# Attention, routing and experts on one core: VectorE's order in the attention step, with the sum of places between the reciprocal and o_n and the last gate instructions in the next step

## The chip, the cores and the metric

The kernel runs on one core of a Trainium2 chip. The metric is the time of one execution in microseconds on the device; it is given as the median of several runs. A profiled execution gives the trace: for each engine when each instruction ran and what released it. TensorE multiplies matrices (its weight loads have a row of their own, PEld), VectorE (DVE), ScalarE (ACT) and GpSimd (POOL) work on elements, and SyncE (SP) issues most of the DMAs.

## The reference

Cross attention with 16 heads for 32 batch rows of 100 tokens against 361 keys, and then a mixture of 16 experts with the two best chosen and a fixed capacity; cut to what matters here:

```python
x = x + attention(layernorm(x), ctx, ctx, ...)          # softmax(q k^T) v, heads joined, Wo
x2d = layernorm(x).reshape(tokens, d)
logits = x2d @ router_w.T + router_b
vals, idx = top_k(logits, 2)
gates = softmax(vals, axis=-1)
oh = (idx.reshape(-1)[:, None] == arange(E)[None, :])
pos = take_along_axis(cumsum(oh, axis=0) - 1, flat_e[:, None], axis=1)[:, 0]   # place in the expert's queue
kept = pos < capacity
denom = sum(gates * kept2, axis=-1, keepdims=True)
gates = where(kept2, gates / (denom + 1e-09), 0.0)
slot = flat_e * capacity + pos
...                                                     # experts on packed rows, gathered back with the gates
x = x + out
```

## The kernel before

The first part of the program goes through the 32 batch rows in a software pipeline. Every engine has a list of work for one step, and the pieces of a step belong to different batch rows: the table LAG says how many steps behind the first piece each stage is. Steps 0 to 7 and the last ones are written out; the 24 between run in a loop of three steps. Within an engine the order is the order in which the code is written; between engines there are semaphores only. The second part, the experts, starts when the first is done and is touched by the change in two lines only.

One step on TensorE: the 16 products of queries and keys for the maxima (`peak`, L868, one per head, into three PSUM banks, so that product h waits for maximum h−3, and product 2 for maximum 0); the transpose of the 16 maxima (`turn_peaks`, L876); twelve score products (L848, numbered 0 to 11, of which 9 to 11 belong to the row before and come first); the products with the values (L891); and between them the smaller products, which share the two PSUM banks `turn0` and `turn1`. Each bank has a fixed round of readers. On `turn1` the round is: normalised x turned, xn2 turned, queries, second half of the keys, `places`, `o_n` turned, output product. So the transposes of `o_n` (L815) wait for `on`, when `o_n` is written, and for `places`, when the product that was in the bank before is read.

VectorE takes in a step the 16 maxima (L656), the statistics of two layer norms, the two best experts (`choose`, L671 to L677), the reciprocal of the softmax sums and `o_n` (L755, L757), and the routing: `places` adds the running count of each expert to the count of this row (L685), `place_of` picks the place of the chosen experts (L688), `pos` sums it (L690). `gate_row` and `gate_part` form slot, spill and weights; `gate_total`, `gate_inverse` and `gate_share` (L716 to L730) end in `scatter_row` and in the gate in `tag`.

GpSimd takes normalisations, the low parts `q_hl` (L494), `ctx_l` (L498) and `k_l` (L502) of the split operands, and, at the stage `gate` (L485 and L488), `hold` and the two scatter DMAs of `tag` by `scatter_row`. It waits there for the event `gate`. SyncE issues 24 DMAs a step: the copy of the turned maxima (written by ScalarE as `neg_max_t`) into a row of `q_stack` (L325), which score product 0 needs; ten copies for the second half of one batch row's stacked queries and keys; loads; and ten copies for the first half of the next row, the last two of which (L354) wait until the first four have landed.

Of the kernel before, what the change touches and what calls it, by code (L numbers as in the profile page):

```python
# [69 lines left out]
def build(nc, x, ctx_t, wq_t, bq, wk_t, bk, wv_t, bv, wo_t, bo, router_t, router_b, w1, b1, w2, b2, sums):  # L70
# [17 lines left out]
    with stack:  # L88
# [110 lines left out]
        def ps(name, shape):  # L199
# [22 lines left out]
            "mv2 xn2 pv_out d1_ps on d2_ps ont d3_ps x1 xn2t_ps xn2t lg_ps lg top8_at chosen "  # L222
            "pf_ps places pos ge slot spilled to_row rstd2 weight part total inverse gate max_ps max_t").split()}
        for t in range(KD):
# [73 lines left out]
        with nc.Block() as block:  # L298
# [129 lines left out]
            def _(pool):  # L428
# [43 lines left out]
                def step(st):  # L472
# [8 lines left out]
                    if st.has("gate"):  # L481
                        b = st.buf("gate")
                        st.after("to_row", "gate")
                        st.after("gate", "gate")
                        nc.gpsimd.tensor_tensor(hold[:, b:b + 1], hold[:, 3:4], hold[:, 4:5], ALU.add)  # L485
                        for k in range(2):
                            pool.wait_ge(s_zero, 32)
                            nc.gpsimd.indirect_dma_start(  # L488
                                tag_table, bass.IndirectOffsetOnAxis(ap=scatter_row[b][:, k:k + 1].bitcast(U32), axis=0),
                                tag[b][:, k, :], None).then_inc(s_scatter[b], 16)  # L490
# [134 lines left out]
            def _(dve):  # L625
# [53 lines left out]

                def count(st):  # L680
                    if st.has("route"):

                        b = st.buf("route")
                        st.after("pf_ps", "route")
                        nc.vector.tensor_tensor(places[b][:], turn[1][0:TOK, 0:2 * EXPERTS].rearrange("p (n e) -> p n e", n=2),  # L685
                                                places[(b - 1) % NB][:, 1:2, :].to_broadcast([TOK, 2, EXPERTS]), ALU.add).then_inc(S["places"], 1)
                        st.after("places", "route")
                        nc.vector.tensor_tensor(place_of[b][:], chosen[b][:], places[b][:, 0:1, :].to_broadcast([TOK, 2, EXPERTS]), ALU.mult)  # L688
                        dve.drain()
                        nc.vector.tensor_reduce(pos[b][:], place_of[b][:], AXIS_X, ALU.add).then_inc(S["pos"], 1)  # L690

                def gate_row(st):

                    if st.has("route"):
                        b = st.buf("route")
                        at = top8_at[b][:, 0:2]
                        nc.vector.scalar_tensor_tensor(spill[b][:], at, float(TOKENS - CAPACITY), slots_no[:], ALU.mult, ALU.add)
                        st.after("pos", "route")
                        nc.vector.scalar_tensor_tensor(slot[b][:], at, float(CAPACITY), pos[b][:], ALU.mult, ALU.add).then_inc(S["slot"], 1)
                        st.after("slot", "route")  # L700
                        nc.vector.scalar_tensor_tensor(spill_on[b][:], pos[b][:], float(CAPACITY), spill[b][:], ALU.is_ge, ALU.mult).then_inc(S["spilled"], 1)
                        st.after("ge", "route")
                        nc.vector.scalar_tensor_tensor(weight[b][:], pos[b][:], float(CAPACITY), ratio[b][:], ALU.is_lt, ALU.mult).then_inc(S["weight"], 1)
                        nc.vector.tensor_tensor(tag[b][:, :, 1:2], tag[b][:, :, 1:2], step_no[:].unsqueeze(2), ALU.add)

                def gate_part(st):
                    if st.has("route"):
                        b = st.buf("route")
                        st.after("weight", "route")
                        nc.vector.scalar_tensor_tensor(part_sum[b][:], ratio[b][:, 1:2], 1e-9, weight[b][:, 0:1], ALU.mult, ALU.add).then_inc(S["part"], 1)  # L710

                def gate_total(st):
                    if st.has("route"):
                        b = st.buf("route")
                        st.after("spilled", "route")
                        nc.vector.tensor_tensor(scatter_row[b][:], slot[b][:], spill_on[b][:], ALU.add).then_inc(S["to_row"], 1)  # L716
                        st.after("part", "route")
                        nc.vector.scalar_tensor_tensor(weight_sum[b][:], weight[b][:, 1:2], 1e-9, part_sum[b][:], ALU.add, ALU.add).then_inc(S["total"], 1)

                def gate_inverse(st):  # L720
                    if st.has("route"):
                        b = st.buf("route")
                        st.after("total", "route")
                        nc.vector.reciprocal(weight_inv[b][:], weight_sum[b][:]).then_inc(S["inverse"], 1)

                def gate_share(st):
                    if st.has("route"):
                        b = st.buf("route")
                        st.after("inverse", "route")
                        nc.vector.tensor_tensor(tag[b][:, :, 0:1], weight[b][:].unsqueeze(2),  # L730
                                                weight_inv[b][:].unsqueeze(1).to_broadcast([TOK, 2, 1]), ALU.mult).then_inc(S["gate"], 1)

                def step(st):
# [3 lines left out]
                    peak(st, 2)  # L737
                    peak(st, 3)
                    peak(st, 4)
                    peak(st, 5)  # L740
                    peak(st, 6)
# [8 lines left out]
                    if st.has("output"):  # L750
# [3 lines left out]
                        heads = turn[0][0:TOK, 0:HEADS * TILE_V].rearrange("p (h c) -> p h c", h=HEADS)  # L754
                        nc.vector.reciprocal(inv_sum[b][:].unsqueeze(2), heads[:, :, DH:DH + 1])  # L755
                        dve.drain()
                        nc.vector.tensor_tensor(o_n[b][:].rearrange("p (h d) -> p h d", h=HEADS), heads[:, :, 0:DH],  # L757
                                                inv_sum[b][:].unsqueeze(2).to_broadcast([TOK, HEADS, DH]), ALU.mult).then_inc(S["on"], 1)
                    peak(st, 10)
                    count(st)  # L760
# [23 lines left out]
                    peak(st, 15)  # L784
                    gate_total(st)
                    gate_inverse(st)
                    gate_share(st)
                    if st.i is None and st.base < 2:

# [259 lines left out]
        s_spare = sem("spare_rows")  # L1049
        for n in "rows_ps0 rows_ps1 rows_h0 rows_h1 rows_l0 rows_l1 spare token index index_seen token_seen zeroed".split():  # L1050
            T[n] = sem("x_" + n)
# [55 lines left out]
        with nc.Block() as block:  # L1107
# [260 lines left out]
            def _(pool):  # L1368
# [37 lines left out]
                for b in range(NB):  # L1406
                    pool.wait_ge(s_stored[b], 16 * len(range(b, BATCH, NB)))
                nc.gpsimd.memset(rows_out[0][:], 0.0).then_inc(T["zeroed"], 1)
                for ahead in range(2):
                    gather_rows(Expert(pool, ahead - 1, None, {}))  # L1410
                pool.wait_ge(T["zeroed"], 1)
                pool.dma_start(sums[1 + TOKENS:, :].rearrange("(t r) d -> r t d", r=ROWS), rows_out[0][:]).then_inc(s_spare, 16)
# [41 lines left out]
```

## Time and profile before

| what | us |
| --- | --- |
| median of 3 runs | 1033.47 |
| lowest and highest of them | 1033.26, 1039.06 |
| the profiled execution's own time | 1038.96 |
| its span, first to last instruction | 1037.2 |
| busy in the span: TensorE, VectorE, ScalarE, GpSimd | 924.9, 672.7, 591.4, 623.1 |

The profile counts busy time over the whole span, with both parts of the program and their ends in it. What the attention steps wait for is read from a stretch in which nothing else runs; 130 to 580 us is such a stretch. An idle time stands in brackets behind an instruction, with the engine and line that ended it. Instructions of one line that follow one another are merged (x2). The name `turn` stands for both banks, `xn` for the two normalised inputs; `top` and `x_all` are `top8` and `x1_all`.

### The profile page before, as it was taken

The numbers are of one execution on the slowest core, as the hardware profiler recorded it, in microseconds if no ns is written. First come the engines' busy times: TensorE is split into PE (matmuls) and PEld (weight loads), VectorE is DVE, ScalarE is ACT, GpSimd is POOL, SyncE is SP. The second block draws the span as 40 slices with busy tenths as digits, with TensorE's granted clock in tenths as the row PEclk, the third lists the DMA queues.
The fourth block names the chain that finished last, engine by engine and source line by source line (L and its number), as shares of the span: only waits on it lengthen the run. The fifth ranks groups of instructions, "written<-read, shape, count | busy, mean of one in ns | idle before, by whom it ended". The sixth has DMA issues, their size and how long they took to land. (4 is left out here: it accounts for less than half of the span.)

```text
span 1037.2 us, 24985 instructions
## 1 busy us (share of the span) xinstructions
PE 924.9 (89%) x8740; PEld 820.9 (79%) x8740; DVE 672.7 (65%) x1729; ACT 591.4 (57%) x1317; POOL 623.1 (60%) x669
## 2 busy tenths in 40 slices
PE   2659999999999999999999844999999999999993
PEld 1558888888888888888887723999888898989892
DVE  3336778787878787877877633665566665566641
ACT  1436667677776767676765532555555555545551
POOL 4835666666666666676652335267666666666645
PEclk9879999999999999999999865999999999999997
DMA  4455556565656566666544215256555565555533
GB/s 121 121 140 132 147 133 153 131 156 130 153 134 156 128 151 134 151 146 139 138 110 102 65 56 143 70 131 161 135 130 129 128 147 149 140 136 125 132 65 40
DMA packets 120044, 131.98 MB, mean 127 GB/s; under 512 B 47634, under 2 KB 101573, under 8 KB 120002
## 3 DMA queue, kind: packets, MB, share of 16 engines
q1 hardware_dynamic: 79036, 110.89, 42.0%
q0 software_dynamic: 37312, 17.19, 10.4%
q10 hardware_dynamic: 3654, 3.34, 1.1%
q8 instruction: 25, 0.41, 0.2%
q14 instruction: 17, 0.14, 0.0%
HBM read 60.30 MB, written 15.37 MB: 73 GB/s over the span
## 5 line engine op out<-in xcount | busy, mean ns | idle before, releaser
L656 DVE TENSOR_REDUCE neg_max<-peak_ps 100x1 f32<-100x362 f32 x512 | 259.4, 527 | 115.8 <-PE peak_ps L868 111.8
L543 ACT ACTIVATE probs<-score_ps 120x400 f32<-120x400 f32 (+1 forms) x384 | 191.0, 508 | 94.5 <-PE score_ps L848 92.1
L868 PE MATMUL peak_ps<-k_all,q_stack 96*100 96x362 f32 x512 | 183.0, 364 | 8.9 <-DVE neg_max L656 7.6
L1259 ACT ACTIVATE hidden<-hid_ps,b_sb 128x500 f32<-128x500 f32 x128 | 86.7, 678 | 167.9 <-PE hid_ps L1198 143.7
L848 PE MATMUL score_ps<-q_stack,k_all 128*120 128x200 f32 (+1 forms) x768 | 157.4, 288 | 13.6 <-DMA q_stack<-neg_max_t 13.0
L848 PEld LDWEIGHTS score_ps<-q_stack,k_all 128*120 128x120 f32 (+1 forms) x768 | 122.3, 186 | 38.4 <-issue 29.9
L1380 POOL DMA_INDIRECT out_x<-rows_out,token x64 | 140.1, 2190 | 18.9 <-issue 18.9
L1336 DVE TENSOR_TENSOR hid_l<-hidden,hid_h 128x500 fp32r<-128x500 f32 x128 | 86.0, 672 | 29.4 <-ACT hid_h L1261 29.1
L1392 POOL DMA_INDIRECT rows_in<-token_rows,index x64 | 92.2, 1441 | 18.1 <-issue 18.1
L868 PEld LDWEIGHTS peak_ps<-k_all,q_stack 96*100 96x100 f32 x512 | 86.1, 169 | 16.3 <-DVE neg_max L656 14.6
L1214 PE MATMUL out_ps<-w,hid_h 128*125 128x256 f32 x512 | 94.5, 282 | 3.2 <-DVE hid_l L1336 3.2
L1214 PE MATMUL out_ps<-k_all,hid_h 128*125 128x256 f32 x512 | 94.6, 283 | 2.5 <-DVE hid_l L1336 2.3
L891 PE MATMUL pv_ps<-probs,v_ones 120*32 120x100 f32 (+1 forms) x3072 | 93.7, 255 | 0.0
L1214 PEld LDWEIGHTS out_ps<-k_all,hid_h 128*125 128x125 f32 x512 | 81.8, 186 | 9.8 <-DVE hid_l L1336 5.1
L1214 PEld LDWEIGHTS out_ps<-w,hid_h 128*125 128x125 f32 x512 | 81.7, 186 | 9.8 <-DVE hid_l L1336 5.3
L1261 ACT ACTIVATE hid_h<-hid_ps,b_sb 128x500 fp32r<-128x500 f32 x128 | 85.9, 671 | 0.0
L1198 PE MATMUL hid_ps<-rows_h,k_all 128*128 128x500 f32 x256 | 80.6, 398 | 1.7 <-DVE rows_l L1281 1.7
L1198 PE MATMUL hid_ps<-rows_h,w 128*128 128x500 f32 x256 | 79.4, 391 | 0.0
L494 POOL TENSOR_TENSOR q_hl<-q_t,q_hl 128x400 fp32r<-128x400 f32 x32 | 33.4, 1042 | 71.9 <-DVE q_hl L748 71.9
L488 POOL DMA_INDIRECT tag_table<-tag,scatter_row x64 | 66.0, 1031 | 17.5 <-issue 17.5
L891 PEld LDWEIGHTS pv_ps<-probs,v_ones 120*32 120x32 f32 (+1 forms) x3072 | 65.1, 110 | 13.3 <-issue 11.5
L1214 PE MATMUL out_ps<-k_all,hid_l 128*125 128x256 f32 x256 | 72.0, 281 | 0.0
(151 smaller groups left out, 2073.2 us busy)
## 6 DMA issues: line engine op xcount, KB each, us to landing
x_all<-in_w SPq DMA_DIRECT2D x16, 1024.0 KB
w_raw<-in_w SPq DMA_DIRECT2D x16, 1024.0 KB, 5.3
q_stack<-q_hl SPq DMA_DIRECT2D x256, 50.0 KB, 3.5
ctx_in<-in_ctx_t SPq DMA_DIRECT2D x32, 362.0 KB, 5.5
k_all<-k_h SPq DMA_DIRECT2D x128, 90.5 KB, 3.4
k_all<-k_l SPq DMA_DIRECT2D x128, 90.5 KB, 2.3
k_all<-k_all SPq DMA_DIRECT2D x64, 181.0 KB, 2.6
q_stack<-q_stack SPq DMA_DIRECT2D x64, 100.0 KB, 2.1
```

Of the source, the lines that this page charges most:

```text
L543: nc.scalar.activation(probs[u % RING][0:n, :], score_ps[u % 2][0:n, 0:4 * TOK], ACT.Exp).then_inc(S[f"exp{u}"], 1)
L656: nc.vector.tensor_reduce(neg_max[b][:, h:h + 1], peak_bank(b, h + (h > 1))[0:TOK, 0:KEYS_EVEN], AXIS_X, ALU.max, negate=True).then_inc(S[ ...
L848: last = mm(score_ps[u % 2][0:n, at:at + 2 * TOK], k_stack[b][:, p, t, k0:k0 + n], q_stack[b][:, p, t, :, :].rearrange("p e t -> p (e t)") ...
L868: mm(peak_bank(b, h + (h > 1))[0:TOK, 0:KEYS_EVEN], q_stack[b][0:PART_ROWS, p, t, e, :], k_stack[b][0:PART_ROWS, p, t, :], start=True, sto ...
L891: last = mm(pv_ps[32 * j:32 * j + 32, quad * TOK:(quad + 1) * TOK], v_ones[b][0:n, kt, 4 * quad + j, :], held[0:n, j * TOK:(j + 1) * TOK], ...
L1198: last = mm(hid_ps[f % 2][:, 0:CAPACITY], a, b, start=(n == 0), stop=(n == len(terms) - 1))
L1214: last = mm(out_ps[p][0:ROWS, t // 2, t % 2, :], h[g % HR][:, t * ROWS:(t + 1) * ROWS], w[p][:, g, :], start=(g == 0 and n == 0 and t % 2 ...
L1259: nc.scalar.activation(hidden[f % 2][:], hid_ps[f % 2][:, 0:CAPACITY], ACT.Gelu, bias=b1_sb[p][:, f:f + 1]).then_inc(T[f"gelu{f}"], 1)
L1261: nc.scalar.activation(hid_h[f % HR][:], hid_ps[f % 2][:, 0:CAPACITY], ACT.Gelu, bias=b1_sb[p][:, f:f + 1]).then_inc(T[f"gelu_h{f}"], 1)
L1336: nc.vector.tensor_tensor(hid_l[f % HR][:], hidden[f % 2][:], hid_h[f % HR][:].bitcast(F32), ALU.subtract).then_inc(T[f"hid_l{f}"], 1)
L1380: nc.gpsimd.indirect_dma_start(sums, bass.IndirectOffsetOnAxis(ap=token[p][:, t:t + 1].bitcast(U32), axis=0), rows_out[p][:, t, :], None, ...
L1392: nc.gpsimd.indirect_dma_start(rows_in[p][:, t, :], None, token_rows, bass.IndirectOffsetOnAxis(ap=index[p][:, t:t + 1].bitcast(U32), axis ...
```

## The change

On VectorE, the function `count` is cut in three: `places_out` stands between the reciprocal of the softmax sums and `o_n`, `place_chosen` behind `o_n` and ahead of maximum 10, and the sum `pos` stays behind maximum 10. The functions `gate_total`, `gate_inverse` and `gate_share` go from the end of a step, behind maximum 15, into the next step, behind maxima 3 and 4; their stage is `gate` (one later than `route`) in place of `route`. `scatter_row` is formed in `gate_inverse` rather than in `gate_total`. The events `spilled`, `part` and `to_row` go; a drain of VectorE stands ahead of `weight_sum`. GpSimd no longer waits for `to_row`. In the experts' part an event behind a memset on GpSimd is replaced by a drain.

```diff
@@ gpsimd, step
                         b = st.buf("gate")
-                        st.after("to_row", "gate")
                         st.after("gate", "gate")
@@ vector
-                def count(st):
+                def places_out(st):
                     if st.has("route"):
                         b = st.buf("route")
                         st.after("pf_ps", "route")
                         nc.vector.tensor_tensor(places[b][:], turn[1][0:TOK, 0:2 * EXPERTS].rearrange("p (n e) -> p n e", n=2),
                                                 places[(b - 1) % NB][:, 1:2, :].to_broadcast([TOK, 2, EXPERTS]), ALU.add).then_inc(S["places"], 1)
+
+                def place_chosen(st):
+                    if st.has("route"):
+                        b = st.buf("route")
                         st.after("places", "route")
                         nc.vector.tensor_tensor(place_of[b][:], chosen[b][:], places[b][:, 0:1, :].to_broadcast([TOK, 2, EXPERTS]), ALU.mult)
+
+                def count(st):
+                    if st.has("route"):
+                        b = st.buf("route")
                         dve.drain()
                         nc.vector.tensor_reduce(pos[b][:], place_of[b][:], AXIS_X, ALU.add).then_inc(S["pos"], 1)
...
                 def gate_total(st):
-                    if st.has("route"):
-                        b = st.buf("route")
-                        st.after("spilled", "route")
-                        nc.vector.tensor_tensor(scatter_row[b][:], slot[b][:], spill_on[b][:], ALU.add).then_inc(S["to_row"], 1)
-                        st.after("part", "route")
+                    if st.has("gate"):
+                        b = st.buf("gate")
+                        dve.drain()
                         nc.vector.scalar_tensor_tensor(weight_sum[b][:], weight[b][:, 1:2], 1e-9, part_sum[b][:], ALU.add, ALU.add).then_inc(S["total"], 1)
 
                 def gate_inverse(st):
-                    if st.has("route"):
-                        b = st.buf("route")
-                        st.after("total", "route")
+                    if st.has("gate"):
+                        b = st.buf("gate")
+                        st.after("total", "gate")
+                        nc.vector.tensor_tensor(scatter_row[b][:], slot[b][:], spill_on[b][:], ALU.add)
                         nc.vector.reciprocal(weight_inv[b][:], weight_sum[b][:]).then_inc(S["inverse"], 1)
...
@@ vector, step
                     peak(st, 3)
+                    gate_total(st)
                     peak(st, 4)
+                    gate_inverse(st)
+                    gate_share(st)
                     peak(st, 5)
...
                         nc.vector.reciprocal(inv_sum[b][:].unsqueeze(2), heads[:, :, DH:DH + 1])
+                    places_out(st)
+                    if st.has("output"):
                         dve.drain()
                         nc.vector.tensor_tensor(o_n[b][:].rearrange("p (h d) -> p h d", h=HEADS), heads[:, :, 0:DH],
...
+                    place_chosen(st)
                     peak(st, 10)
                     count(st)
...
                     peak(st, 15)
-                    gate_total(st)
-                    gate_inverse(st)
-                    gate_share(st)
@@ gpsimd, experts
-                nc.gpsimd.memset(rows_out[0][:], 0.0).then_inc(T["zeroed"], 1)
+                nc.gpsimd.memset(rows_out[0][:], 0.0)
+                pool.drain()
```

VectorE's order in a looped step, from maximum 9 to maximum 11, before (in brackets the events that a row waits for; `e_peak_ps9` is product 9, `e_pf_ps` the product that `places` reads):

```order
L656 TENSOR_REDUCE neg_max<-peak_ps 100x1 [waits e_peak_ps9]
L755 RECIPROCAL inv_sum<-turn 100x16 [waits e_d1_ps]
L757 TENSOR_TENSOR o_n<-turn,inv_sum 100x256
L656 TENSOR_REDUCE neg_max<-peak_ps 100x1 [waits e_peak_ps10]
L685 TENSOR_TENSOR places<-turn,places 100x32 [waits e_pf_ps]
L688 TENSOR_TENSOR place_of<-chosen,places 100x32 [waits e_places]
L690 TENSOR_REDUCE pos<-place_of 100x2
L656 TENSOR_REDUCE neg_max<-peak_ps 100x1 [waits e_peak_ps11]
```

The same place in the changed kernel:

```order
L655 TENSOR_REDUCE neg_max<-peak_ps 100x1 [waits e_peak_ps9]
L763 RECIPROCAL inv_sum<-turn 100x16 [waits e_d1_ps]
L683 TENSOR_TENSOR places<-turn,places 100x32 [waits e_pf_ps]
L767 TENSOR_TENSOR o_n<-turn,inv_sum 100x256
L690 TENSOR_TENSOR place_of<-chosen,places 100x32 [waits e_places]
L655 TENSOR_REDUCE neg_max<-peak_ps 100x1 [waits e_peak_ps10]
L696 TENSOR_REDUCE pos<-place_of 100x2
L655 TENSOR_REDUCE neg_max<-peak_ps 100x1 [waits e_peak_ps11]
```

`places` went ahead of `o_n`, and `place_of` ahead of maximum 10. VectorE's order from maximum 15 to the first maxima of the next step, before:

```order
L656 TENSOR_REDUCE neg_max<-peak_ps 100x1 [waits e_peak_ps15]
L716 TENSOR_TENSOR scatter_row<-slot,spill_on 100x2 [waits e_spilled]
L718 SCALAR_TENSOR_TENSOR weight_sum<-weight,part_sum 100x1 [waits e_part]
L724 RECIPROCAL weight_inv<-weight_sum 100x1 [waits e_total]
L730 TENSOR_TENSOR tag<-weight,weight_inv 100x2 [waits e_inverse]
L288 REGISTER_ALU
L288 COMPARE_AND_BRANCH
L656 TENSOR_REDUCE neg_max<-peak_ps 100x1 [waits e_peak_ps0]
```

In the changed kernel, from maximum 3 to maximum 5 of the next step:

```order
L655 TENSOR_REDUCE neg_max<-peak_ps 100x1 [waits e_peak_ps3]
L722 SCALAR_TENSOR_TENSOR weight_sum<-weight,part_sum 100x1
L655 TENSOR_REDUCE neg_max<-peak_ps 100x1 [waits e_peak_ps4]
L728 TENSOR_TENSOR scatter_row<-slot,spill_on 100x2 [waits e_total]
L729 RECIPROCAL weight_inv<-weight_sum 100x1
L735 TENSOR_TENSOR tag<-weight,weight_inv 100x2 [waits e_inverse]
L655 TENSOR_REDUCE neg_max<-peak_ps 100x1 [waits e_peak_ps5]
```

Maximum 15 is now followed by maximum 0 directly, with the loop's branch between them in one step of three, and the four gate instructions stand around maximum 4.

## Rows read from the trace of the kernel before

**Rows 1.** Windows, 302 to 454 us: length, busy time, clock, DMA share, GB/s.

```profile
302.38:454.05 151.67, 147.55 (x1775) 131.04 (x1773) 120.31 (x379) 107.03 (x270) 101.79 (x135) 1.00 0.63 143
```

**Rows 2.** Line L876, 149.5 to 538 us: count, duration in ns, first and last start.

```profile
L876 PE MATMUL peak_ps<-ident,neg_max x24: 250/250/253, 149.6 to 537.9; 100*16 100x100 f32 x24
```

**Rows 3.** Waits of the weight loads, 130 to 580 us: total, times, longest.

```profile
PEld peak_ps L868 <- DVE neg_max L656: 13.0, 27, 1.0
PEld turn L815 <- DVE places L685: 10.3, 24, 0.4
...
PEld score_ps L848 <- DMA q_stack<-neg_max_t: 3.5, 7, 1.6
```

**Rows 4.** Timeline of TensorE, turned maxima and product 2 in three steps.

```profile
97.52 0.25 PE L876 MATMUL peak_ps<-ident,neg_max 100*16 100x100 f32 x1
...
97.82 0.33 PE L868 MATMUL peak_ps<-k_all,q_stack 96*100 96x362 f32 x1
...
285.31 0.25 PE L876 MATMUL peak_ps<-ident,neg_max 100*16 100x100 f32 x1
...
286.32 0.41 PE L868 MATMUL peak_ps<-k_all,q_stack 96*100 96x362 f32 x1 [0.55 <-DVE neg_max L656]
...
302.38 0.25 PE L876 MATMUL peak_ps<-ident,neg_max 100*16 100x100 f32 x1
...
303.00 0.41 PE L868 MATMUL peak_ps<-k_all,q_stack 96*100 96x362 f32 x1 [0.16 <-DVE neg_max L656]
```

**Rows 5.** Timeline of the weight loads, score product 0 of two steps.

```profile
100.65 0.28 PEld L848 LDWEIGHTS score_ps<-q_stack,k_all 128*120 128x120 f32 x2 [0.41 <-DMA q_stack<-neg_max_t]
...
305.49 0.35 PEld L848 LDWEIGHTS score_ps<-q_stack,k_all 128*120 128x120 f32 x2
```

**Rows 6.** Waits of SyncE's queue, 130 to 580 us.

```profile
SPq L325 <- ACT neg_max_t L577: 23.0, 17, 9.3
SPq L354 <- DMA k_all<-k_h: 21.0, 19, 2.1
```

**Rows 7.** Timeline of TensorE around the transposes of o_n, two steps; product 13.

```profile
91.06 0.33 PE L868 MATMUL peak_ps<-k_all,q_stack 96*100 96x362 f32 x1
91.31 0.37 PE L815 MATMUL turn<-ident,o_n 100*128 100x100 f32 x2
...
295.78 0.33 PE L868 MATMUL peak_ps<-k_all,q_stack 96*100 96x362 f32 x1
296.29 0.39 PE L815 MATMUL turn<-ident,o_n 100*128 100x100 f32 x2 [0.18 <-DVE places L685]
...
298.30 0.52 PE L868 MATMUL peak_ps<-k_all,q_stack 96*100 96x362 f32 x1
```

**Rows 8.** Timeline of VectorE, 295 to 298 us.

```profile
295.27 0.42 DVE L757 TENSOR_TENSOR o_n<-turn,inv_sum 100x256 f32<-100x256 f32 x1
...
296.06 0.18 DVE L685 TENSOR_TENSOR places<-turn,places 100x32 f32<-100x32 f32 x1
296.27 1.51 DVE L688 TENSOR_TENSOR place_of<-chosen,places 100x32 f32<-100x32 bf16 x1
```

**Rows 9.** Timeline of GpSimd, 294 to 298 us.

```profile
294.68 1.04 POOL L494 TENSOR_TENSOR q_hl<-q_t,q_hl 128x400 fp32r<-128x400 f32 x1 [1.43 <-DVE q_hl L748]
296.00 1.73 POOL L498 TENSOR_TENSOR ctx_l<-ctx_in,ctx_h 128x724 fp32r<-128x724 f32 x1 [0.28 <-ACT ctx_h L605]
```

**Rows 10.** Line L688, whole span: count, least, median and longest duration in ns.

```profile
L688 DVE TENSOR_TENSOR place_of<-chosen,places x32: 191/1507/1520, 108.1 to 616.2; 100x32 f32<-100x32 bf16 x32
```

**Rows 11.** Timeline of VectorE, maxima 4 and 8 of a step.

```profile
306.22 0.53 DVE L656 TENSOR_REDUCE neg_max<-peak_ps 100x1 f32<-100x362 f32 x1 [0.84 <-PE peak_ps L868]
...
310.48 0.54 DVE L656 TENSOR_REDUCE neg_max<-peak_ps 100x1 f32<-100x362 f32 x1 [0.83 <-PE peak_ps L868]
```

**Rows 12.** Timeline of GpSimd, gate and q_hl of that step.

```profile
307.10 0.19 POOL L485 TENSOR_TENSOR hold<-hold 100x1 f32<-100x1 f32 x1
...
311.38 1.04 POOL L494 TENSOR_TENSOR q_hl<-q_t,q_hl 128x400 fp32r<-128x400 f32 x1 [1.53 <-DVE q_hl L748]
```

More of the change, by code:

```diff
@@ L222, in build @@
             "mv2 xn2 pv_out d1_ps on d2_ps ont d3_ps x1 xn2t_ps xn2t lg_ps lg top8_at chosen "
-            "pf_ps places pos ge slot spilled to_row rstd2 weight part total inverse gate max_ps max_t").split()}
+            "pf_ps places pos ge slot rstd2 weight total inverse gate max_ps max_t").split()}
         for t in range(KD):
@@ L700, in gate_row @@
                         st.after("slot", "route")
-                        nc.vector.scalar_tensor_tensor(spill_on[b][:], pos[b][:], float(CAPACITY), spill[b][:], ALU.is_ge, ALU.mult).then_inc(S["spilled"], 1)
+                        nc.vector.scalar_tensor_tensor(spill_on[b][:], pos[b][:], float(CAPACITY), spill[b][:], ALU.is_ge, ALU.mult)
                         st.after("ge", "route")
@@ L709, in gate_part @@
                         st.after("weight", "route")
-                        nc.vector.scalar_tensor_tensor(part_sum[b][:], ratio[b][:, 1:2], 1e-9, weight[b][:, 0:1], ALU.mult, ALU.add).then_inc(S["part"], 1)
+                        nc.vector.scalar_tensor_tensor(part_sum[b][:], ratio[b][:, 1:2], 1e-9, weight[b][:, 0:1], ALU.mult, ALU.add)
                 def gate_total(st):
-                    if st.has("route"):
-                        b = st.buf("route")
-                        st.after("spilled", "route")
-                        nc.vector.tensor_tensor(scatter_row[b][:], slot[b][:], spill_on[b][:], ALU.add).then_inc(S["to_row"], 1)
-                        st.after("part", "route")
+                    if st.has("gate"):
+                        b = st.buf("gate")
+                        dve.drain()
                         nc.vector.scalar_tensor_tensor(weight_sum[b][:], weight[b][:, 1:2], 1e-9, part_sum[b][:], ALU.add, ALU.add).then_inc(S["total"], 1)
                 def gate_inverse(st):
-                    if st.has("route"):
-                        b = st.buf("route")
-                        st.after("total", "route")
+                    if st.has("gate"):
+                        b = st.buf("gate")
+                        st.after("total", "gate")
+                        nc.vector.tensor_tensor(scatter_row[b][:], slot[b][:], spill_on[b][:], ALU.add)
                         nc.vector.reciprocal(weight_inv[b][:], weight_sum[b][:]).then_inc(S["inverse"], 1)
                 def gate_share(st):
-                    if st.has("route"):
-                        b = st.buf("route")
-                        st.after("inverse", "route")
+                    if st.has("gate"):
+                        b = st.buf("gate")
+                        st.after("inverse", "gate")
                         nc.vector.tensor_tensor(tag[b][:, :, 0:1], weight[b][:].unsqueeze(2),
@@ L1049, in build @@
         s_spare = sem("spare_rows")
-        for n in "rows_ps0 rows_ps1 rows_h0 rows_h1 rows_l0 rows_l1 spare token index index_seen token_seen zeroed".split():
+        for n in "rows_ps0 rows_ps1 rows_h0 rows_h1 rows_l0 rows_l1 spare token index index_seen token_seen".split():
             T[n] = sem("x_" + n)
```

1 line of the change is left out of this document (removed).

## The prediction

> **What bounds the kernel now.** I read the stretch that the change touches, the attention steps, in this order: the windows, the waits of TensorE's weight loads, TensorE's own timeline, then the engines that release it. In the windows TensorE is busy 147.55 of 151.67 us at a granted clock of 1.00, VectorE 120.31 and GpSimd 101.79 [rows 1]. So a step lasts as long as TensorE's queue, and a gain has to be a hole in that queue. T is below the start of the transpose of the sixteen maxima (L876), once a step. Between the first and the last T of [rows 2] lie 23 steps in 388.3 us, 16.88 us each.
>
> The holes are few [rows 3]: in 130 to 580 us weight loads wait 13.0 us for maxima (27 times), 10.3 us for `places` (24 times), and 3.5 us for the copy of the turned maxima into `q_stack` (7 times). The first two are what the diff aims at.
>
> Hole A, maximum 0 late. In front of score product 2 the maxima's products stand; product 2 waits for maximum 0. It starts at T+0.62 in the step at 302.38 and at T+1.01 in the step at 285.31, but at T+0.30 in the step at 97.52, in which VectorE has no routing yet [rows 4]. So 0.32 us are lost, or 0.71. One step in three is of the long kind, the one behind the branch of VectorE's loop of three steps.
>
> Hole B, `places` late. The transposes of `o_n` need `o_n` and also `turn[1]`, which `places` is the last to read. They start 0.51 us behind product 11 (295.78 to 296.29), and 0.25 us behind it in a step without routing (91.06 to 91.31) [rows 7]. So 0.26 us a step are at stake. The waiting loads give more, 10.3 us over 24, that is 0.43 [rows 3], but part of a load's wait lies under a product that still runs. I take 0.30.
>
> **The change, part by part.**
>
> *Places ahead of o_n.* `o_n` ran from 295.27 to 295.69; `places` (0.18) now stands between it and the reciprocal [rows 8]. Its matmul is done by then, and part of the 0.18 lies in the time for which `o_n` waits for the reciprocal anyway, so I let `o_n` end 0.1 us later than before, near 295.8, and with it both conditions hold. Before, `places` ended at 296.24. The transposes' natural start is 296.0: hole B closes, −0.30 us. If `o_n` slips by the whole 0.18, 0.07 less.
>
> *place_of ahead of maximum 10.* It takes 1.51 us from 296.27, that is to 297.78, and GpSimd's subtraction `ctx_l` runs from 296.00 to 297.73 [rows 8, 9]. Its least time is 0.19 us [rows 10]. So it waits there for GpSimd, and the three maxima behind it are late, which feeds hole A. In the new order it would start behind `o_n`, at 295.7 to 295.8, just as `q_hl` ends on GpSimd (295.72) and 0.2 to 0.3 us ahead of `ctx_l` at 296.00. I take 0.2 us of VectorE, in place of 1.5, and no wait on TensorE: maximum 10, which stood between `o_n` and `places`, then starts some 0.2 us later than before, and product 13, which needs it, stands as late as 298.30 [rows 7].
>
> *Four gate instructions into the next step.* `scatter_row`, `weight_sum`, the reciprocal and the product into `tag`, some 0.55 us between maximum 15 and the next maximum 0, now lie behind maxima 3 and 4. VectorE sits idle there: 0.84 us ahead of maximum 4 and 0.83 ahead of maximum 8 [rows 11]. Maxima 5 to 7 and `chosen` move by half a us at most, which the 0.83 takes up. Without that cover it would cost 0.55 us a step. Together with the 1.3 us from `place_of`, hole A closes on VectorE's side.
>
> *GpSimd's queue.* Its `hold` now waits for a `tag` made in the same step. `hold` stands at 307.10 [rows 12]; maximum 4 ends at 306.75, so `tag` is there at about 307.4, or 307.7 if `scatter_row` has to wait for a GpSimd addition. Behind `hold` are two scatter DMAs, then `q_hl`, `ctx_l` and `k_l`, on which SyncE's copies wait. But `q_hl` itself waits 1.53 us for VectorE [rows 12]. Cost nothing.
>
> *What is late next.* Scores 0 need the turned maxima, which go over ScalarE and one DMA of SyncE. In the step at 97.52, where hole A is absent, the load for scores 0 comes at T+3.13, held for 0.41 us by that copy; in the step at 302.38 it comes at T+3.11 with hole A in front [rows 5]. So in two steps of three hole A only hides the copy, and its closing brings nothing; in the third it brings about 0.39. Mean 0.13 us, not 0.45.
>
> The period then is 16.88 − 0.30 − 0.13, and without the 0.1 that late copies now cost (3.5 us over 27 steps), about 16.35 us. That is where SyncE's own cycle lies. It waited for the maxima 23.0 us in 17 steps, one of which, 9.3, is the end of the stretch [rows 6]; the other 13.7 over 26 steps are a spare of 0.53 us, so its own cycle has a mean of 16.88 − 0.53 = 16.35. It spreads, since 21.0 us in 19 steps (up to 2.1) go to transfers that must land ahead of the copies within `q_stack` and `k_all` [rows 6]. With 19 waits of 1.1 us and 8 of none, the mean distance from their mean of 0.78 is 0.46. Two equal means, one of which spreads so, give a mean maximum of 0.2 us above either. I take 16.55 us: −0.33 us × 23 = −7.6 us. Six steps outside the 23 have both holes too; at 0.4 us, near hole B's upper value, they give −2.4 us. Semaphores that go, the memset behind GpSimd's drain, the end of the attention (the same four instructions in the same order behind the last step): 0 ± 0.3.
>
> **The sum** is −10.0 us. Against the profiled execution's own 1038.96 us (span 1037.2 and 1.8 around it) that is 1029.0. That execution stands 5.5 us above the median of the runs, 1033.47, at the upper of their two levels; nothing of the sum depends on that, so the forecast for the median is 1023.5 us.
>
> **The rivals.**
>
> 1. SyncE keeps pace. Where it runs late, its waits for `k_l` fall away, and its transfers may land sooner. Then each step takes 16.35: −0.53 × 23 − 2.4 = −14.6 us, 1018.9. For: its copies wait for the landing only in 19 steps of 27. Against: with shorter steps the same bytes are moved in less time. Chance 0.18.
>
> 2. `place_of` misses its gap. It needs GpSimd idle for 0.19 us, and the gap on GpSimd is 0.28 [rows 9], met only if my sum of three durations holds. If `ctx_l` comes first, `place_of` ends at 297.73 as now, but maximum 10 is behind it: 297.7 to 298.2, a maximum taking 0.53 [rows 11]. Product 13, at 298.0 after hole B's gain, then waits 0.2 to 0.3 us: hole B's gain is given back. What stays is hole A's 0.13 and the late copies' share, some 0.2 us × 23 + 1 = −5.5 us, 1028. For: the 1.51 us come in nearly every looped step. Against: all three times hang on TensorE's queue in a part of the step without holes, and so keep their distance. Chance 0.20. The Trainium skill, "SBUF — State Buffer", section "Who interferes with whom", has this as a rule: a VectorE instruction with two SBUF inputs and a GpSimd instruction that reads SBUF exclude each other, and whichever starts first keeps the shared ports for its whole length. The 1.51 us that end with `ctx_l` agree; by that rule the moved gate instructions can also be held by GpSimd's additions, and `place_of` wins only if it is first.
>
> 3. Slower: the gate holds up GpSimd. If `tag` comes over 1.5 us later than `hold` now stands, beyond the wait that `q_hl` has in hand, then `q_hl`, `ctx_l`, `k_l` and with them SyncE's copies move back, and the shift copy at their end holds scores 0. To outweigh the gain it must be 2 us late; at 2.5 us the price is 1.0 − 0.53 us × 23 = +11 us, 1044. It would take two of GpSimd's long instructions ahead of the four, which stand in 0.6 us. Chance 0.06.
>
> **How the numbers follow.** The forecast has 0.56: own range 1019 to 1027.5, since the spread of SyncE's cycle may cost 0.1 to 0.4 us above the mean, and hole B may be 0.26 or 0.43. The range over all cases, 1017 to 1030.5, takes in rivals 1 and 2 and leaves out the third and the ends. A measurement here tells about 1%, 10.3 us, from no change. The forecast lies just inside that: 0.25 of its 0.56 is beyond it, with rival 1 gives 0.43 faster; rival 2 and the rest give 0.52 within; rival 3 0.05 slower.
>
> **What would show it.** In the profile after: no wait of the `o_n` transposes for VectorE, and at most 0.25 us between product 11 and them; `place_of` at 0.2 us; product 2 at T+0.30 in all steps; the load for scores 0 at T+3.1 or later with waits for the copy of maxima in most steps, 0.4 us each and more; SyncE's wait for the maxima shrinking from 0.53 us to near 0.2; looped steps of 16.55 us. I am wrong if `place_of` stays at 1.5 us (rival 2), if `q_hl` no longer waits for VectorE (rival 3), or if another wait than the copy stands at scores 0.

## The result and the profile after

The changed kernel takes 1025.89 us, the median of four runs (1022.22 to 1030.64), beside 1034.63 for the kernel before in the same session (1033.26 to 1039.06): a ratio of 0.990, 95% interval 0.9874 to 0.9925. The forecast was 1023.5 us in a range of 1017.0 to 1030.5.

The profiled execution took 1030.64 us with a span of 1028.8, so the span is 8.4 us shorter than before. T is again the start of the transpose of the maxima, now L884. First that line between 148 and 533 us, with count, duration in ns, first and last start (answers to [rows 2]):

```profile
L884 PE MATMUL peak_ps<-ident,neg_max x24: 249/251/252, 148.1 to 532.8; 100*16 100x100 f32 x24
```

The 23 looped steps last 384.6 us (388.3 before). One of them, from T = 182.47 to 203.77, lasts 21.30 us, for a reason that comes further down; the other 22 have a mean of 16.51, where 16.55 was forecast. Of the 8.4 us, 3.7 lie in the 23 steps, 1.5 ahead of the first T and 3.2 behind the last.

Windows of nine steps (the columns of [rows 1]: length, busy time of TensorE, its loads, VectorE, ScalarE, GpSimd, clock, DMA share, GB/s):

```profile
301.68:450.55 148.87, 145.44 (x1775) 130.41 (x1773) 110.31 (x380) 107.10 (x270) 101.84 (x135) 1.00 0.63 146
```

VectorE does the same work in 10 us less busy time, 1.1 us a step: `place_of` takes 1.33 us less, and `weight_sum`, below, 0.18 more. TensorE still has 3.4 us of holes in this stretch. Waits of its weight loads, 130 to 580 us (total, times, longest; answers to [rows 3]):

```profile
PEld score_ps L856 <- DMA q_stack<-neg_max_t: 18.6, 21, 2.4
```

The row for `places` is gone, and of the 27 waits of `peak` for a maximum one of 0.2 us is left; the wait for the copy of the turned maxima, 3.5 us in 7 waits before, is now 18.6 in 21. TensorE's timeline, T and product 2 of two steps ([rows 4]), and product 11 with the `o_n` transposes ([rows 7]):

```profile
284.72 0.25 PE L884 MATMUL peak_ps<-ident,neg_max 100*16 100x100 f32 x1
...
285.02 0.33 PE L876 MATMUL peak_ps<-k_all,q_stack 96*100 96x362 f32 x1
...
295.49 0.33 PE L876 MATMUL peak_ps<-k_all,q_stack 96*100 96x362 f32 x1
295.66 0.34 PE L823 MATMUL turn<-ident,o_n 100*128 100x100 f32 x2
...
301.68 0.25 PE L884 MATMUL peak_ps<-ident,neg_max 100*16 100x100 f32 x1
...
301.99 0.33 PE L876 MATMUL peak_ps<-k_all,q_stack 96*100 96x362 f32 x1
```

Product 2 starts at T+0.30 in every looped step, and the transposes 0.17 us behind product 11 (0.51 before). VectorE and GpSimd there ([rows 8, 9, 11, 12]):

```profile
294.82 0.12 DVE L683 TENSOR_TENSOR places<-turn,places 100x32 f32<-100x32 f32 x1
295.04 0.42 DVE L767 TENSOR_TENSOR o_n<-turn,inv_sum 100x256 f32<-100x256 f32 x1
295.38 0.18 DVE L690 TENSOR_TENSOR place_of<-chosen,places 100x32 f32<-100x32 bf16 x1
295.48 0.53 DVE L655 TENSOR_REDUCE neg_max<-peak_ps 100x1 f32<-100x362 f32 x1
...
304.44 0.33 DVE L722 SCALAR_TENSOR_TENSOR weight_sum<-weight,part_sum 100x1 f32<-100x1 f32 x1
305.98 0.53 DVE L655 TENSOR_REDUCE neg_max<-peak_ps 100x1 f32<-100x362 f32 x1 [1.20 <-PE peak_ps L876]
```

```profile
294.38 1.04 POOL L493 TENSOR_TENSOR q_hl<-q_t,q_hl 128x400 fp32r<-128x400 f32 x1 [1.45 <-DVE q_hl L756]
295.70 1.74 POOL L497 TENSOR_TENSOR ctx_l<-ctx_in,ctx_h 128x724 fp32r<-128x724 f32 x1 [0.28 <-ACT ctx_h L604]
...
306.93 0.19 POOL L484 TENSOR_TENSOR hold<-hold 100x1 f32<-100x1 f32 x1 [0.72 <-DVE tag L735]
```

`place_of` meets the gap between `q_hl` (ends 295.42) and `ctx_l` (starts 295.70); over the whole span its median is 181 ns, where it was 1507 [rows 10]. `hold` waits for `tag`, as forecast, and `q_hl` still waits 1.45 us for VectorE, so nothing behind `hold` was held up.

What stands at scores 0: weight loads of score product 0 in three steps (T = 203.77, 284.72, 301.68; answers to [rows 5]), and SyncE's issues of the copy with what is ahead of it in the first two:

```profile
206.55 0.35 PEld L856 LDWEIGHTS score_ps<-q_stack,k_all 128*120 128x120 f32 x2
...
288.57 0.28 PEld L856 LDWEIGHTS score_ps<-q_stack,k_all 128*120 128x120 f32 x2 [1.15 <-DMA q_stack<-neg_max_t]
...
305.31 0.28 PEld L856 LDWEIGHTS score_ps<-q_stack,k_all 128*120 128x120 f32 x2 [0.84 <-DMA q_stack<-neg_max_t]
```

```profile
203.01 0.59 SPq L354 DMA_DIRECT2D k_all<-k_all  x1
204.72 0.52 SPq L325 DMA_DIRECT2D q_stack<-neg_max_t  x1
...
285.23 0.51 SPq L354 DMA_DIRECT2D q_stack<-q_stack  x1
285.78 0.59 SPq L354 DMA_DIRECT2D k_all<-k_all  x1
286.48 0.52 SPq L325 DMA_DIRECT2D q_stack<-neg_max_t  x1
```

In the step at 203.77 SyncE is early: the copy leaves at T+0.95 and the load starts at T+2.78 without a wait. In the step at 284.72 SyncE comes from its last two copies (L354), the copy leaves at T+1.76, and the load at T+3.85. In 14 of the 22 steps it leaves later than T+1.0. SyncE's waits, 130 to 530 us: the one for the landed transfers is as long as in [rows 6], and the one for the maxima, 10.4 us in 14 waits in this stretch before, is down to 1.9 in 3, so SyncE has no time in hand:

```profile
SPq L354 <- DMA k_all<-k_h: 21.8, 20, 2.2
...
SPq L325 <- ACT neg_max_t L576: 1.9, 3, 1.1
```

It helps to cut a looped step in two at the first matmul of score product 0: the **front**, T to there, and the **back**, from there to the next T. Means over the 23 looped steps of each trace, for the changed kernel without its 21.30 us step; "late" counts the copies that leave after T+1.0. The kernels other than before and after are told below.

| kernel | front us | back us | step us | late copies |
| --- | --- | --- | --- | --- |
| before | 3.41 | 13.47 | 16.88 | 9 of 23 |
| places moved only | 3.53 | 13.10 | 16.64 | 16 of 23 |
| gate instructions moved only | 3.20 | 13.52 | 16.72 | 12 of 23 |
| after | 3.39 | 13.12 | 16.51 | 14 of 22 |
| before, copy issued early | 3.36 | 13.44 | 16.80 | 0 of 23 |
| after, copy issued early | 2.89 | 13.05 | 15.94 | 0 of 23 |

Of the 0.37 us that the change gains in a step, 0.35 are in the back, where hole B was. In the front hole A is gone and the copy stands in its place.

**The long step.** TensorE around score product 0 of the step at 182.47, and windows of it:

```profile
187.58 0.46 PE L856 MATMUL score_ps<-q_stack,k_all 128*120 128x200 f32 x2 [2.08 <-DMA q_stack<-neg_max_t]
...
188.05 1.65 PE L953 MATMUL turn<-xn_t,wq_sb 128*128 128x100 f32 x8
```

```profile
182.47:187.60 5.13, 3.04 (x42) 2.41 (x39) 2.30 (x7) 2.85 (x8) 3.83 (x7) 1.00 0.40 91
187.60:191.00 3.40, 3.40 (x19) 3.38 (x19) 1.67 (x6) 1.77 (x5) 1.29 (x3) 0.60 0.47 112
191.00:194.90 3.90, 3.90 (x35) 3.57 (x35) 1.55 (x7) 1.54 (x4) 0.95 (x1) 0.50 0.65 123
194.90:203.77 8.87, 8.87 (x107) 8.02 (x107) 6.92 (x25) 5.98 (x14) 5.23 (x5) 0.99 0.51 141
```

The copy left at T+3.00 here, TensorE stood idle for 2.08 us, and then the granted clock is 0.50 to 0.60, the lower level of 1.2 GHz, until about 194.9. The back of this step takes 16.19 us in place of 13.12: 3.1 us on top of the wait itself.

### The profile page after: what moved, and what is told of

Its sections match the earlier page's. It is cut to its first block and busy times, and to the rows that moved or that the text cites. A ratio compares the mean times of both kernels' runs of the same rounds, so it can differ in the third digit from the quotient of the medians.

```text
span 1028.8 us, 24994 instructions
## 1 busy us (share of the span) xinstructions
PE 920.5 (89%) x8740; PEld 823.1 (80%) x8740; DVE 641.5 (62%) x1729; ACT 590.5 (57%) x1317; POOL 622.2 (60%) x669
## 3 DMA queue, kind: packets, MB, share of 16 engines
q0 software_dynamic: 37312, 17.19, 10.4%
## 5 line engine op out<-in xcount | busy, mean ns | idle before, releaser
L856 PE MATMUL score_ps<-q_stack,k_all 128*120 128x200 f32 (+1 forms) x768 | 159.6, 290 | 25.0 <-DMA q_stack<-neg_max_t 24.4
L876 PE MATMUL peak_ps<-k_all,q_stack 96*100 96x362 f32 x512 | 180.9, 360 | 0.4 <-DVE neg_max L655 0.3
L876 PEld LDWEIGHTS peak_ps<-k_all,q_stack 96*100 96x100 f32 x512 | 86.3, 170 | 3.0 <-DVE neg_max L655 1.3
L487 POOL DMA_INDIRECT tag_table<-tag,scatter_row x64 | 65.9, 1030 | 16.2 <-issue 16.2
```

The lines of the kernel that those rows point to most:

```text
L856: last = mm(score_ps[u % 2][0:n, at:at + 2 * TOK], k_stack[b][:, p, t, k0:k0 + n], q_stack[b][:, p, t, :, :].rearrange("p e t -> p (e t)") ...
L876: mm(peak_bank(b, h + (h > 1))[0:TOK, 0:KEYS_EVEN], q_stack[b][0:PART_ROWS, p, t, e, :], k_stack[b][0:PART_ROWS, p, t, :], start=True, sto ...
```

## The experiments

The theory at this point: holes A and B close as the diff says, each by its own half, and SyncE, late with the copy, takes back hole A's part. The rivals: `place_of` carries both holes; SyncE's whole cycle is the bound wherever the copy stands; the gate half costs something on GpSimd.

**The two halves.** Places only, against before:

```diff
+                    places_out(st)
+                    if st.has("output"):
                         dve.drain()
...
+                    place_chosen(st)
                     peak(st, 10)
```

> The kernel before, with places and place_of moved as in the change and the four gate instructions left at the end of the step. My theory: hole B closes (no wait of the o_n transposes for VectorE, 0.17 us behind product 11), place_of falls from 1.5 to 0.2 us, and VectorE gains so much by it that hole A closes too, but for some 0.1 us in the step behind the loop's branch. So nearly all of the change's gain: 0.990 of the time before, 1025 us. Rival: the gate instructions are what makes maximum 0 late; then the wait of product 2 stays at 0.3 us a step and the ratio is 0.993 or more.

Gate instructions only, against the changed kernel (the places back behind maximum 10):

```diff
-                    places_out(st)
...
-                    place_chosen(st)
                     peak(st, 10)
+                    places_out(st)
+                    place_chosen(st)
```

> The changed kernel with places and place_of back behind maximum 10; only the gate instructions are moved. My theory: hole B stays (0.43 us of waiting loads in each step), place_of stays at 1.5 us, hole A closes except for 0.1 to 0.2 us behind the loop's branch. Of that only the long wait of every third step counts, the copy of the maxima taking the place of the rest: 0.996 of the time before, 1029 to 1031 us. Rival: hole A counts in full (0.45 us a step): 0.989.

Measured: places only 0.9916 (0.9884 to 0.9948), gate only 0.9945 (0.9925 to 0.9965). Waits of the weight loads, places only and then gate only:

```profile
PEld peak_ps L878 <- DVE neg_max L656: 13.2, 27, 1.1
...
PEld score_ps L858 <- DMA q_stack<-neg_max_t: 5.8, 11, 1.5
```

```profile
PEld score_ps L855 <- DMA q_stack<-neg_max_t: 12.1, 20, 1.5
PEld turn L822 <- DVE places L683: 10.4, 24, 0.4
```

Each half closes exactly one hole. With `place_of` at 182 ns hole A stays in full, 13.2 us in 27 waits as before: my expectation that the places would shorten it missed. And gate only closes hole A, with product 2 at T+0.30 in all 23 steps, while `place_of` still takes 1.50 us. VectorE's timeline shows why, maxima 11 to 13 in one row in the kernel before, then 12 and 13 with places only:

```profile
297.96 1.42 DVE L656 TENSOR_REDUCE neg_max<-peak_ps 100x1 f32<-100x362 f32 x3
```

```profile
296.95 0.54 DVE L656 TENSOR_REDUCE neg_max<-peak_ps 100x1 f32<-100x362 f32 x1 [0.40 <-PE peak_ps L878]
297.99 0.53 DVE L656 TENSOR_REDUCE neg_max<-peak_ps 100x1 f32<-100x362 f32 x1 [0.50 <-PE peak_ps L878]
```

With places only, maxima 12 and 13 wait for their products, and 13 ends at 298.52, 3.03 us ahead of the next T (301.55). Before, the three ran without a pause and ended at 299.38, 3.00 us ahead of T (302.38). So by the end of maximum 13 VectorE had made up for `place_of`: what that wasted was time in which VectorE would have stood idle.

**The copy from another queue.** ScalarE issues it right after it has written `neg_max_t`, in the changed kernel and in the kernel before:

```diff
@@ sync, step
...
-                        sp.wait_ge(S["max_t"], st.value(c + 1))
-                        sp.dma_start(q_stack[b][SHIFT_ROW:SHIFT_ROW + 1]...
@@ scalar, behind the turned maxima
...
+                        st.after("max_t", "peaked")
+                        act.dma_start(q_stack[b][SHIFT_ROW:SHIFT_ROW + 1]...
```

> The changed kernel, with the copy of the turned maxima issued by ScalarE right behind the instruction that writes them, in place of SyncE. My theory: after the change SyncE's lateness holds score product 0 (18.6 us of waiting loads). From ScalarE the copy leaves some 0.3 us behind the maxima in every step, so scores 0 start at T+3.0 to 3.2 in all of them; looped steps fall from 16.5 to about 16.2 us, and long waits of TensorE go: 1014 to 1018 us, 0.983. Rival: SyncE's own cycle of 16.35 us bounds the step in any case, through the stacked queries and keys on which product 0 or 8 would then wait: no change against the changed kernel, 0.990. Second rival: ScalarE pays for the issue and its exponentials come late: slower than the changed kernel.

> The kernel before with the copy of the turned maxima issued by ScalarE. My theory: holes A and B hide the copy in most steps of the old order, so only the 3.5 us of late copies go: 0.997 to 0.998, 1030 to 1031 us. Rival: the copy or SyncE bounds the old order too, and the gain is as large as in the changed kernel, 0.99 or less.

Measured: 0.9799 (0.9767 to 0.9831) on the changed kernel, looped steps of 16.20 us; 0.9959 (0.9934 to 0.9984) on the kernel before, steps of 16.83, with both holes there. So SyncE's delay is in the chain, and taking it out pays 0.4% with the holes there and some 1.0% where they are closed (0.990 to 0.980).

**Four on one chip:** the changed kernel again, without an edit; `place_of` behind maximum 10; ScalarE's xn_t copy ahead of values 2, which makes the turned maxima ready earlier; and this order together with ScalarE's issue.

```diff
@@ vector, step (place_of late)
-                    place_chosen(st)
                     peak(st, 10)
+                    place_chosen(st)
@@ scalar, step (xn_t first): behind the xn_t copy
-                    values(st, 2, turn[0], "valued")
...
+                    values(st, 2, turn[0], "valued")
```

> The changed kernel once more, on the same chip as the three below, as their yardstick: 0.990 of the time before.

> The changed kernel with place_of behind maximum 10 again, places left ahead of o_n. The trace with places alone showed that hole A stays although place_of takes 0.2 us, so my reading that its 1.5 us feed hole A is in doubt. New theory: place_of waits for ctx_l again (1.5 us), but VectorE makes up for it while it waits for products 12 and 13 (0.40 and 0.49 us idle in the changed kernel), and holes A and B stay closed: same as the changed kernel within 0.3%, 0.990 of before. Old theory, as in the prediction: the 1.5 us reach maximum 0, and some 0.3 us of hole A come back in each step: 0.995.

> The changed kernel, with ScalarE's copy of the turned xn ahead of the copy of the last values, so that neg_max_t is written some 0.2 us sooner; the copy of the maxima stays with SyncE. Theory, SyncE bounds the step: its lateness stays and nothing is gained beyond 0.1%: 0.989 to 0.990 of before. Rival, the chain from ScalarE to the copy bounds it: 0.2 us in each of 23 steps, 0.985.

> The same order on ScalarE, and the copy of the maxima issued by ScalarE. With SyncE out of the chain the 0.2 us count: scores 0 at T+2.8 to 2.9 where nothing is late, looped steps of 16.0 us in place of 16.2: 0.975 to 0.977 of before, some 1010 to 1013 us. Rival: the landing of the copy, which spreads with the other transfers, bounds it: 0.980, as with the copy alone.

Measured: 0.9909 (0.9876 to 0.9943), 0.9861 (0.9834 to 0.9888), 0.9889 (0.9857 to 0.9921) and 0.9775 (0.975 to 0.98). The changed kernel repeats its gain. xn_t first gives nothing that can be told from it. `place_of` behind maximum 10 takes 1.66 us again and lengthens the back a little (13.25 for 13.12). Its ratio is if anything lower, though the two intervals overlap, with steps of 16.49 against 16.58 of the changed kernel on that chip, and 9 late copies of 23 against 17. ScalarE's issue with xn_t first has steps of 16.14, where I had expected 16.0.

**The copy earlier in SyncE's own row:** ahead of the wait for the landed first copies and the last two copies (L354), so at the end of SyncE's previous step and not at the start of the next. `maxima`, which `copy_maxima` calls, holds the two lines that leave the start of the step.

```diff
@@ sync, step: the copy goes from the start of the step
-                    c = r - 2 - LAG["peaked"]
...
-                        sp.wait_ge(S["max_t"], st.value(c + 1))
-                        sp.dma_start(q_stack[b][SHIFT_ROW:SHIFT_ROW + 1]...
...
-                    first_half(st, r - 3, first_a)
+                    first_half(st, r - 3, first_a, lambda: maxima(st, r - 1 - LAG["peaked"]))
@@ in first_half, ahead of the wait for the landed copies
+                    copy_maxima()
```

> The changed kernel with one thing moved on SyncE: the copy of the maxima for the batch of five steps back is issued ahead of SyncE's wait for the landed halves and ahead of the step's last two copies, instead of at the start of its next step. Theory (SyncE, late by its own row of 24 issues and that wait, is what keeps the looped steps at 16.5 us): the copy leaves at about T+0.95 in nearly every step, the load for scores 0 starts at about T+3.1, its waits for the copy are no longer over about 0.4 us, looped steps about 16.2 us, ratio about 0.980, as where ScalarE issues the copy. Rival (SyncE's whole cycle of issues is the bound, wherever the copy stands in it): steps stay at 16.4 to 16.5 us, ratio 0.988 to 0.992.

> As the kernel with the early issue on SyncE, and ScalarE copies xn_t ahead of values 2, so that the turned maxima are ready earlier. Theory: the copy leaves at about T+0.73, the load for scores 0 starts at about T+2.9, looped steps about 16.0 us, ratio 0.975 to 0.978, as where ScalarE issues the copy in that order, without ScalarE paying its 0.54 us for the issue. Rival (SyncE's cycle is the bound): no better than the changed kernel with that order alone, 0.987 to 0.992.

With them, `place_of` behind maximum 10 once more, now where ScalarE issues the copy and xn_t is first:

> The kernel in which ScalarE issues the copy and xn_t goes first, with place_of written behind maximum 10 of the step. Theory (place_of's later place helped the changed kernel only by keeping TensorE's step at SyncE's pace): with SyncE out of the chain it saves nothing and its waiting for GpSimd costs 0.1 to 0.2 us a step, ratio 0.978 to 0.982, against 0.9775 without it. Rival (the place helps by itself, as it lets the maxima 10 and 11 or the o_n start earlier): 0.975 or less.

Measured: 0.9713 (0.9681 to 0.9745), 0.9706 (0.9679 to 0.9734) and 0.9809 (0.9778 to 0.9839). With the early issue alone the kernel runs in 1010.11 us, and both kernels are beaten. Its L886, the window of the 23 steps, the waits of TensorE's loads (130 to 580 us) and of SyncE (130 to 530), and SyncE around one T (302.39):

```profile
L886 PE MATMUL peak_ps<-ident,neg_max x24: 250/250/253, 142.8 to 509.5; 100*16 100x100 f32 x24
```

```profile
142.79:509.49 366.70, 366.70 (x4533) 333.92 (x4531) 286.88 (x968) 270.70 (x690) 260.20 (x346) 1.00 0.60 150
```

```profile
PEld score_ps L858 <- DMA q_stack<-neg_max_t: 3.0, 4, 1.6
...
SPq L359 <- ACT neg_max_t L578: 21.0, 25, 2.2
```

```profile
303.33 0.52 SPq L359 DMA_DIRECT2D q_stack<-neg_max_t  x1
303.90 0.59 SPq L345 DMA_DIRECT2D q_stack<-q_stack  x1
304.53 0.59 SPq L345 DMA_DIRECT2D k_all<-k_all  x1
305.16 0.60 SPq L342 DMA_DIRECT2D q_stack<-q_hl  x1
```

TensorE is busy for all 366.70 us. The copy leaves at T+0.95 in every looped step (302.39 to 303.33 here), the load for scores 0 comes at T+2.72 in most of them, and the wait for landed transfers has no row any more: during SyncE's wait for the maxima they land. The rival, SyncE's cycle as the bound, falls. My 16.2 us was too long too, and so were the 16.0 that I expected with xn_t first: I had taken them from ScalarE's issue, whose copies land after a median of 2.0 us, against 1.7 from SyncE's queue here. Readying the maxima still earlier (xn_t first) gives nothing more: TensorE has no idle time left in these steps that it could fill. And `place_of` behind maximum 10 now costs what was expected: 0.9809 beside 0.9775 without it, whose intervals just overlap, with steps of 16.43 against 16.14. So its place doesn't help by itself. That it kept TensorE at SyncE's pace in the changed kernel fits the fewer late copies there, but wasn't shown.

**The change's own worth.** The early issue on the kernel before, the same diff:

> The kernel before (without the change), with SyncE's early issue of the copy alone. Theory (the change is worth about 0.65 us a looped step, the two holes of 0.3 us each, and SyncE's lateness hid part of that): both holes stay, product 2 at T+0.62 and the o_n transposes 0.5 us behind product 11; looped steps 15.94 + 0.65, about 16.6 us; with the first step some 5 us earlier, ratio 0.987 to 0.990, so that the change on top of the early issue is worth 1.6 to 1.9%. Rival (the two add up, and the change is worth 1.0% with or without SyncE's delay): 0.981, looped steps about 16.35 us.

Measured: 0.9954 (0.9933 to 0.9976). Its T line, waits of loads (130 to 580 us), and SyncE's (130 to 530):

```profile
L878 PE MATMUL peak_ps<-ident,neg_max x24: 249/251/252, 146.8 to 533.3; 100*16 100x100 f32 x24
```

```profile
PEld peak_ps L870 <- DVE neg_max L658: 12.9, 27, 1.0
...
PEld turn L817 <- DVE places L687: 10.3, 24, 0.4
...
SPq L359 <- ACT neg_max_t L579: 35.8, 23, 2.7
```

Both holes are there and no load waits for the copy; SyncE waits. Adding up falls: 0.5% for the early issue alone, 1.0% for the change alone, 2.9% for both. My own 0.987 to 0.990 missed too. On top of the early issue the change is worth 0.9713 / 0.9954 = 0.976. The size that I expected, 0.65 us a step, was too small: steps of 16.80 against 15.94 make 0.86, of which 0.47 lie in the front and 0.39 in the back. I had put each hole at 0.3, and had left out that every third step, behind the loop's branch, has a long hole A (product 2 at T+1.02 to T+1.07 there, T+0.6 in the others).

## Why the prediction was right or wrong

*TensorE's holes bound the step*: right; without holes the step is 15.94 us of matmuls.

*Hole B, −0.30*: the back is 0.35 shorter with the change and 0.37 with places only, 0.39 where no copy is late (13.44 to 13.05). Right, a little small.

*`place_of` in 0.2 us, in a gap on GpSimd*: right, 0.18 in the looped steps. Rival 2 didn't come, but its mechanism is seen behind the loop, where GpSimd goes from `q_hl` straight to `k_l`:

```profile
542.55 1.58 DVE L690 TENSOR_TENSOR place_of<-chosen,places 100x32 f32<-100x32 bf16 x1
```

```profile
541.35 1.03 POOL L493 TENSOR_TENSOR q_hl<-q_t,q_hl 128x400 fp32r<-128x400 f32 x1 [1.46 <-DVE q_hl L756]
542.34 1.74 POOL L501 TENSOR_TENSOR k_l<-k_full,k_h 128x724 fp32r<-128x724 f32 x1
```

It starts 0.2 us behind `k_l` and ends with it, at 544.1. The Trainium skill, "SBUF — State Buffer", section "Who interferes with whom", says that the first to start keeps the shared ports; these rows agree.

*`place_of` feeds hole A, and its 1.3 us help to close it*: wrong. Places only leaves hole A whole, and gate only closes it alone. The row of `place_of`'s 1.51 us [rows 8] told what VectorE loses, not what the next wait of TensorE depends on; the rows of VectorE behind it show that maximum 13 ended no later, against T, than without the 1.5 us.

*Gate instructions hidden behind maxima 3 and 4, GpSimd at no cost*: right. VectorE still idles 1.20 us ahead of maximum 4, and `q_hl` waits for VectorE, which excludes rival 3. `weight_sum` takes 0.33 there instead of 0.15, and ends with a subtraction on GpSimd (304.77), under that idle time.

*What is late next*: the copy, and by SyncE: right in kind. Two sizes in it were off, against each other. Hole A's closing was put at 0.13 us a step, because in the step at 97.52 the load came at T+3.13 anyhow [rows 5]. That one copy was slow: in the loop a copy that leaves at T+0.95 lets the load start at T+2.72, and hole A is worth 0.47 (fronts of 3.36 and 2.89). And SyncE's lateness costs more than the 0.2 us of the forecast: it takes all of that back but 0.02 (fronts of 3.41 and 3.39), nearly half a us a step: a late copy leaves later, and it lands later too (last section). Forecast for the front, all terms together: −0.13 − 0.1 + 0.2 = −0.03. That the sum came out, 16.51 for 16.55, is in this part luck: two misses that cancel.

*SyncE's own cycle of 16.35*: wrong as a bound. It was a row of issues with a wait for landing in it; with that wait behind the copy, SyncE has 21.0 us in 25 waits to spare at a step of 15.94. The spare of 0.53 us a step was misread as well: two of the 16 waits that it was taken from come after the loop, and up to 530 us there are 10.4 us in 14 waits, some 0.45 a step. After the change 1.9 us are left, under 0.1 a step, where near 0.2 was forecast. Rival 1 put the same thing down to SyncE keeping pace, which it didn't in the changed kernel.

*Outside the looped steps*: −2.4 forecast, −4.7 in the two profiled executions (1.5 ahead and 3.2 behind). Of the 3.2, 2.3 lie in one step behind the loop, 17.55 us from T = 555.21 before and 15.24 after. The one before has a stretch at the lower clock in it, which the one after has not, so part of the −4.7 need not be the change's:

```profile
560.00:565.00 5.00, 5.00 (x54) 4.60 (x56) 3.88 (x12) 2.73 (x6) 0.00 (x0) 0.66 0.63 148
```

The long looped step, +4.4 against the mean before (21.30 − 16.88), was not foreseen. The profiles' sum, −8.1 for 22 steps, +4.4 and −4.7, is −8.4, where −10.0 was forecast.

## What to carry to other kernels

Two causes that end at nearly the same time hide each other: close the first and the time hardly moves, so look up what would be late next and try to move that too; here 0.5% and 1.0% became 2.9%. Where a queue issues DMAs in a row, the one that the critical engine waits for goes ahead of the queue's own waits, not behind them. A long instruction is worth only what the next wait of the bounding engine depends on, so follow its engine to the first place where it idles again.

## What the runs showed of the hardware beyond what was expected

A wait of 2.08 us on a TensorE that was otherwise busy was followed by a stretch of some 7 us at the lower clock, and the step lost 3.1 us more than the wait itself; in the kernel with xn_t first the same came behind an idle time of 2.14 us, with a step of 21.35 us and this window:

```profile
180.76:202.11 21.35, 19.21 (x199) 17.32 (x197) 12.63 (x44) 12.29 (x30) 11.32 (x15) 0.84 0.49 118
```

The idle time of 0.85 us ahead of score product 0 at 288.57 changed nothing; the clock is 1.00 from 301.68 to 450.55, with such waits in it. How long the wait is does not settle it: 1.47 us ahead of score product 0 at 152.72 in the changed kernel left the clock at 1.00 (148.14 to 165.85), and 1.34 us ahead of it at 559.33 in the kernel before stand in front of the 0.66 shown above. Both long steps are among the first of the loop, where the copy was latest (T+2.80 and T+3.00 in the first and third of the changed kernel).

The copy of the maxima is 6.2 KB in every kernel, and yet from SyncE's queue its median time from issue to landing is 1.7 us before, 1.7 with the early issue and 2.0 in the changed kernel. There it goes with the distance to the two copies of L354. The 11 looped copies that leave 0.11 us behind the end of L354's last issue land after 2.0 to 2.1 us, as the one at 286.48, and the 8 that leave 0.49 us or more behind it after 1.7, as the one at 204.72. No run changed that distance alone. With the early issue, on either kernel, every copy stands ahead of the two.
